# Transposing DMAs for two of the six transposes in the outer attention of a sandwich block on Trainium2

## The diff under test

Two of the six transposes of an iteration, `lnT` (of `o_lnx`) and `oT` (of `o_ob`), are taken out of PE's and ACT's programs. SyncE issues a transposing DMA from SBUF to SBUF for each instead. ACT waits for the DMA before it writes `o_lnx` anew, DVE before it writes `o_ob` anew (`normal`, first group of heads), and PE before the projection that reads the result. SyncE's loads of x, which stood in a row at the start, and its stores of the first residual are merged into one loop with them.

```diff
+    D_lnT, D_oT = [sem("D_lnT_0"), sem("D_lnT_1")], [sem("D_oT_0"), sem("D_oT_1")]
...
-    TURNS = {0: ("kT", 1), 2: ("oT", -1), 3: ("m1", 0), 5: ("lnT", 3), 6: ("m0", 1), 7: ("qT", 2)}
+    TURNS = {0: ("kT", 1), 3: ("m1", 0), 6: ("m0", 1), 7: ("qT", 2)}
     MAIN = [("q", 0, 2), ("q", 1, 2), ("k", 0, 2), ("k", 1, 2), ("o", 0, -1), ("o", 1, -1), ("v", 0, 1), ("v", 1, 1)]
...
-        sp.wait_ge(D_wO[1], 16)
-        load_x(2)
...
-        for t in range(NT):
-            sp.wait_ge(oG_x, t + 1)
-            if t >= 2:
-                sp.wait_ge(D_x1[t % 2], 16 * (t // 2))
-            sp.dma_start(d_x1[:, t * D:(t + 1) * D], xt(t)).then_inc(D_x1[t % 2], 16)
+
+        def turn(dst, src, signal):
+
+            sp.dma_start(bass.AP(dst, 0, [[D, 128], [128, 8], [1, 128]]), src[:], transpose=True).then_inc(signal, 16)
+
+        for it in ITS:
+            if ok(it - 1):
+                t = it - 1
+                sp.wait_ge(oV_o, 4 * t + 4)
+                if t:
+                    sp.wait_ge(oP_pj, pj_no["o", 1, t - 1] + 1)
+                turn(o_oT, o_ob, D_oT[t % 2])
+            if ok(it - 2):
+                t = it - 2
+                sp.wait_ge(oG_x, t + 1)
+                if t >= 2:
+                    sp.wait_ge(D_x1[t % 2], 16 * (t // 2))
+                sp.dma_start(d_x1[:, t * D:(t + 1) * D], xt(t)).then_inc(D_x1[t % 2], 16)
+            if ok(it + 3):
+                t = it + 3
+                sp.wait_ge(oA_ln, t + 1)
+                if t >= 3:
+                    sp.wait_ge(oP_pj, pj_no["v", 1, t - 3] + 1)
+                turn(o_lnT[t % 3], o_lnx, D_lnT[t % 2])
+            if it < 0:
+                sp.wait_ge(D_wO[it + 4], 16)
+                load_x(it + 5)
...
             if half == 0 and k == "q":
-                pe.wait_ge(*turned["lnT", t])
+                pe.wait_ge(D_lnT[t % 2], 16 * (t // 2 + 1))
             if half == 0 and k == "o":
-                pe.wait_ge(*turned["oT", t])
+                pe.wait_ge(D_oT[t % 2], 16 * (t // 2 + 1))
...
         def turned_out(k, t):
-            dst = {"lnT": o_lnT[t % 3], "oT": o_oT, "m0": mT[0], "m1": mT[1]}[k]
-            n = 128 if k in ("m0", "m1") else D
-            act.activation(dst[:], tbf[:, 0:n], AF.Identity)._wait_ge(oP_T, turn_no[k, t] + 1).then_inc(oA_T, 1)
+            act.activation(mT[k == "m1"][:], tbf[:, 0:128], AF.Identity)._wait_ge(oP_T, turn_no[k, t] + 1).then_inc(oA_T, 1)
...
                     if p == 3 and ok(it + 3):
+                        if it + 3:
+                            act.wait_ge(D_lnT[it % 2], 16 * ((it + 2) // 2 + 1))
                         act.activation(o_lnx[:], xt(it + 3), AF.Identity, bias=o_lnm, scale=o_lrs)._wait_ge(
...
         def normal(t, g):
+            if g == 0 and t:
+                dve.wait_ge(D_oT[(t - 1) % 2], 16 * ((t - 1) // 2 + 1))
```

More of the change, by code:

```diff
@@ L348, in sync_program @@
         load_x(1)
-        sp.wait_ge(D_wO[1], 16)
-        load_x(2)
[L351 to L359, removed]
-        for t in range(NT):
-            sp.wait_ge(oG_x, t + 1)
-            if t >= 2:
-                sp.wait_ge(D_x1[t % 2], 16 * (t // 2))
-            sp.dma_start(d_x1[:, t * D:(t + 1) * D], xt(t)).then_inc(D_x1[t % 2], 16)
+        def turn(dst, src, signal):
[22 more added lines that the diff above has]
+                load_x(it + 5)
+            if it == -1:
+                for t, n in ((m_low, "m_low"), (m_upi, "m_upi")):
+                    sp.dma_start(t[:], dram[n]).then_inc(D_const2, 16)
+                for l in range(2):
+                    for n, t in ((f"lng{l}", lng[l]), (f"lnb{l}", lnb[l]), (f"b1a{l}", b1a[l]), (f"b1g{l}", b1g[l])):
+                        sp.dma_start(t[:], dram[n]).then_inc(D_const2, 16)
         for l in range(2):
@@ L585, in turn @@
                 return
[L586 to L594, removed]
+            src = o_h[k == "kT"]
+            pe.wait_ge(oG_k if k == "kT" else oG_q, t + 1)
             for j in range(8):
```

## What the kernel has to compute

```python
# x: 8 x 2048 x 1024, one batch element per core
def outer(x):                       # 16 heads of 64, causal window of 256
    q = rmsnorm(x @ wq.T + bq); k = rmsnorm(x @ wk.T + bk); v = x @ wv.T + bv
    attn = softmax(mask(q @ k.T / 8))
    return (attn @ v) @ wo.T + bo
x = x + layernorm(outer(layernorm(x)))
x = x + layernorm(inner(layernorm(x)))  # two layers of local attention and a GEGLU FFN
```

## Where the time went without the edit

| | before |
|---|---|
| median time (3 runs) | 2327.98 us (2326.76 to 2328.99) |
| the profiled execution: its time, span of its slowest core | 2330.09 us, 2328.3 us |
| spans of the 8 cores | 2314.9 to 2328.3 us |
| PE busy over the span | 2032.1 us (87%) |
| 200 to 300 us: PE, DVE, ACT, POOL busy | 97.29, 59.41, 58.44, 60.47 us |
| 200 to 300 us: granted TensorE clock, DMA busy share | 1.00, 0.05 |
| chain of waits by engine | PE 64%, DVE 17%, POOL 8%, DMA 4% |

### Profiler output for the unedited kernel

How to read it: one execution, slowest core, us unless ns; L and a number is a source line. 1 busy time by engine, 2 the same in 40 slices (tenths; PEclk the granted TensorE clock), 3 DMA queues, 4 the chain that set the end, 5 groups by cost and what they waited for, 6 DMA issues and landing times.

```text
span 2328.3 us, 37998 instructions; the slowest of 8 cores (2314.9 to 2328.3 us)
## 1 busy us (share of the span) xinstructions
PE 2032.1 (87%) x14544; PEld 984.2 (42%) x14544; DVE 1068.0 (46%) x1971; ACT 839.4 (36%) x1313; POOL 841.2 (36%) x945
## 2 busy tenths in 40 slices
PE   3799999996689997499999999689996499999998
PEld 1345555543244443244444443244543244444443
DVE  1355555552487786321332111487776311333334
ACT  1356556654355554311121100355554211122211
POOL 3556666563776662100100000776662100101101
PEclk8899999998799999599999999799998699999999
DMA  9400000014700000245304450700000255305723
GB/s 172 130 10 20 19 19 20 19 30 90 129 8 8 9 4 10 46 73 80 69 10 73 73 85 10 121 8 8 9 4 10 46 77 81 63 28 107 156 60 105
DMA packets 78876, 122.24 MB, mean 53 GB/s; under 512 B 5788, under 2 KB 55580, under 8 KB 78704
## 3 DMA queue, kind: packets, MB, share of 16 engines
q0 software_dynamic: 62320, 81.22, 21.6%
q1 hardware_dynamic: 16384, 38.60, 5.2%
HBM read 167.47 MB, written 16.78 MB: 79 GB/s over the span
## 4 chain that ended last, share of the span: by engine, by line
PE 64%; DVE 17%; POOL 8%; DMA 4%; issue 3%; ACT 3%; DVEq 0%; POOLq 0%; ACTq 0%; SPq 0%
PE pJ L685 7%; PE pJ L902 6%; PE pX L902 6%; PE pJ L827 4%; DVE cols L1171 4%; PE pJ L886 3%; PE pJ L887 3%; PE pS L886 3%; PE tbf L887 3%; PE tr L886 3%; PE pX L886 3%; PE pS L887 3%; PE pX L887 3%; POOL cols L438 2%; DMA h2B<-x_sb 2%
## 5 line engine op out<-in xcount | busy, mean ns | idle before, releaser
L420 POOL DMA_DIRECT2D w1bf<-w1p x44 | 39.6, 900 | 578.2 <-PE tbf L887 504.3
L1009 ACT ACTIVATE i_pt<-pX 128x768 bf16<-128x768 f32 (+2 forms) x232 | 159.1, 686 | 244.5 <-PE pX L782 232.9
L1171 DVE TENSOR_REDUCE cols<-pS 128x2 f32<-128x768 f32 (+2 forms) x232 | 185.0, 797 | 89.3 <-PE pS L756 85.8
L1301 DVE SCALAR_TENSOR_TENSOR geglu<-pX,b1a_sb,gelu 128x512 bf16<-128x512 f32 x88 | 62.0, 746 | 262.4 <-PE pX L887 262.4
L1118 DVE TENSOR_REDUCE cols<-pS 128x2 f32<-128x768 f32 (+2 forms) x128 | 115.1, 899 | 136.9 <-PE pS L618 122.7
L902 PE MATMUL pJ<-w2bf,geglu 128*128 128x512 bf16 x704 | 159.8, 380 | 1.8 <-DVE x_sb L1315 1.8
L902 PE MATMUL pX<-w2bf,geglu 128*128 128x512 bf16 x704 | 159.8, 380 | 0.0
L886 PE MATMUL pJ<-ln2T,w1bf 128*128 128x512 bf16 x352 | 138.2, 392 | 8.0 <-DVE ln2T L1271 4.3
L1071 ACT ACTIVATE gelu<-pS,b1g_sb 128x512 f32<-128x512 f32 (+1 forms) x88 | 55.7, 683 | 243.3 <-PE pS L887 243.3
L887 PE MATMUL pJ<-ln2T,w1bf 128*128 128x512 bf16 x352 | 138.0, 392 | 0.0
L1301 DVE SCALAR_TENSOR_TENSOR geglu<-tr,b1a_sb,gelu 128x512 bf16<-128x512 f32 (+1 forms) x44 | 33.0, 750 | 221.2 <-PE tbf L887 221.2
(11 more groups left out here) (196 smaller groups left out, 4295.9 us busy)
## 6 DMA issues: line engine op xcount, KB each, us to landing
w1bf<-w1p POOLq DMA_DIRECT2D x40, 1024.0 KB, 8.2
w2bf<-w POOLq DMA_DIRECT2D x2, 5376.0 KB, 39.3
x_scratch<-x_sb SPq DMA_DIRECT2D x16, 512.0 KB, 2.6
x1b<-x_scratch SPq DMA_DIRECT2D x16, 512.0 KB, 4.9
h2B<-x_sb POOLq DMA_DIRECT2D x32, 254.0 KB, 2.6
out<-x_sb SPq DMA_DIRECT2D x15, 512.0 KB, 3.0
i_wqkv<-wqkv POOLq DMA_DIRECT2D x2, 3072.0 KB, 23.9
x_sb<-x SPq DMA_DIRECT2D x1, 4096.0 KB, 17.9
```

Source lines behind the costliest of these rows:

```text
L1009: act.activation(bass.AP(IB[e // NT].pt[n % 3], 0, [[768, 128], [384, 2], [1, w]]), bass.AP(pX, 0, [[1024, 128], [512, 2], [1, w]]), AF.Ex ...
L1171: dve.tensor_reduce(i_mxp[e % 2][u % 2][:, u // 2 * 2:u // 2 * 2 + 2], bass.AP(pS, 0, [[1024, 128], [512, 2], [1, w]]), AX.X, ALU.max)._wa ...
L1301: dve.scalar_tensor_tensor(gg[0:ow, ht * 1024 + half * 512:ht * 1024 + half * 512 + 512], HB[ht % 2][2 + half][0:ow, :], b1a[l][0:ow, ht:h ...
```

## On the chip

The edit cost 1.0% of the run time.

The kernel became slower: its time is 1.0101 times that of before (95% interval 1.0081 to 1.0120), about 2351 us (2350.66 to 2352.66) against 2328.22 us. The profiled execution took 2352.66 us, with a span of 2350.8 us on its slowest core. (In some executions the cores of one die run at a lower granted clock and take up to 2553.89 us; the ratio leaves these out.)

The account below looks back on a forecast made before the run. PE was taken to set the pace of the outer attention, busy 97.29 of 100 us. A gain of 0.45 us in each of 16 iterations, 7 us, gave 2321 us against 2328.22 before, range 2310 to 2385 us.

Parts of the forecast that it names:

- A set of transposes costs PE 0.45 us, and only oT's is gained: Outer attention iteration: each set costs PE 0.45 us; oT's is gained, lnT's becomes longer waiting for POOL's maxima at position 6.
- The DMA takes 3 to 6 us, just in time for the 6.8 us that o_ob stays unwritten: oT's transposing DMA: about 3 to 6 us for 256 KB, against 6.8 us until DVE writes o_ob anew.
- The rival: oT's DMA takes 9.2 us, 2.4 us too late in 15 iterations; kernel about 2364 us; slower by over 0.2%: 0.40.
- Sixteen equal iterations: Whole outer attention: the gain of 0.45 us per iteration counted 16 times, 7 us.
- lnT has over ten microseconds until its projection: lnT's transposing DMA: over ten microseconds are available before the projection that reads its result.

## Review

### Why the prediction was wrong

The prediction was 2321 us, faster, with 0.40 on slower; the kernel takes about 2351 us and is slower by 1.0%. The main cause: three of the 32 transposing DMAs run while large weight loads fill the DMA engines, and take 19.2 and 16.6 us (lnT of the first two tiles) and 26.0 us (oT of tile 13) to land instead of 3.1. With lnT of the first three and oT of the last three tiles back on PE and ACT, and the other 26 left to the DMA, the kernel took 2314.42 us, 13.7 us less than before.

The account by points of the traces (slowest cores): when the first projection of o begins, the changed kernel is 138.1 - 126.7 = 11.4 us late; when the first inner layer's weights are issued, 516.37 - 513.14 = 3.2 us late (8.2 us regained); when the inner layer begins, 605.5 - 579.0 = 26.5 us late (23.3 us lost); at the end 22.5 us.

- **A set of transposes costs PE 0.45 us, and only oT's is gained.** Right in the middle of the stage. An iteration went from 30.81 to 30.36 us, and PE's wait for POOL's maxima from 0.90 to 1.35 us, which swallows lnT's share.
- **The DMA takes 3 to 6 us, just in time for the 6.8 us that o_ob stays unwritten.** Right between the loads: 3.1 us at the median, and DVE doesn't wait there. The rival, a DMA of 9.2 us at 118 ns a packet with 1.6 us of fixed time, was wrong there: SyncE's queue has 33,792 packets more than before, for (7.5% x 2350.8 - 5.2% x 2328.3) x 16 = about 884 us more, 26 ns each. The 118 ns were those of packets of 38.60 MB / 16384 = 2.4 KB. The fixed time was near: 3.1 us less 66 packets of 26 ns on each engine leave 1.4 us. So the chance of 0.40 for a slower kernel was right in its sign by luck: it was priced as 2.4 us in each of 15 iterations, and the loss lay in three transposes.
- **Sixteen equal iterations.** This is the step that failed: the sum multiplied one iteration's gain, read near 270 us, by 16, and put the DMA's own time at nothing in all of them, since the times allowed for it were read there too. The page before already showed the DMA engines at least 90% busy in the first slice, and its list of issues had 3072 KB for each inner layer. The trace before had a direct sign as well: the residual store on SyncE's queue, for which the prediction took the median of 2.6 us, took 9.8 us where it ran beside the first inner layer's weights (issued at 520.3 us). In the first iterations lnT has no slack: PE has no other work until the first tile is turned, so nearly all of its 19.2 us lie on the path: the first projection began 42.45 - 25.71 = 16.7 us later. At the end oT's 6.8 us of slack stand against 26.0 us for tile 13. The store's row in the kernel before:

```profile
DMA to landing us min/median/max: 2.6/2.6/9.8
```

- **lnT has over ten microseconds until its projection.** True in the middle, false for the first tiles, where PE's first projection waited until 42.45 us. With lnT of the first three tiles on PE alone, it began by 24.5 us, and the kernel took 2339.57 us.
- **That the load is what delays oT** is shown from the other side: with the load held back until the last oT had landed, and all transposes left to DMA, oT took at most 4.7 us, and the end of the outer attention took 55.7 us instead of 82.4. The kernel still took 2344.35 us, since the load then came too late for PE and the start was nearly as late as in the changed kernel (136.8 against 138.1 us at the first projection of o).

The Trainium skill ("DMA: Bandwidth & Descriptors", section "Issuing engines are not separate DMA queues") says that DMAs started by different engines run on the same 16 DMA engines and interleave. The trace agrees, since oT on SyncE's queue landed after 26.0 us beside POOL's load, and after at most 4.7 us with that load held back. The same page of the Trainium skill, section "Queues, rings and completion order", says that a DMA engine takes turns between queues packet by packet. The trace agrees here too: from 524 to 540 us, while oT of tile 13 waits, the load's queue moved 835 packets and SyncE's 834 (packets, MB, share of 16 engines):

```profile
q0 software_dynamic: 835, 2.51, 95.4%
q1 hardware_dynamic: 834, 0.21, 10.0%
```

From these rows an estimate can be made. A transpose has 33,792 / 32 = 1056 packets, 66 on each engine. A packet of the load took 95.4% of 16 us on 16 engines, over 835, 292 ns; one of the transpose 31 ns. If each of the 66 waits for one packet of the load, that makes 66 x (292 + 31) ns = 21 us, near the measured 16.6 to 26.0 us. This fits the number of packets and not the bytes: in the kernel before, the store of 512 KB beside the same load took 9.8 us, and two such stores have 288 packets (SyncE's queue from 514 to 545 us, next row); the transpose of 256 KB with its 1056 took 26.0.

```profile
q1 hardware_dynamic: 288, 1.05, 8.7%
```

What stays open: with both ends on PE the kernel gained 13.7 us, where 12 or 13 iterations times 0.45 us explain 5 to 6. The table of points places 2 us ahead of the first projection of o, 8 us up to the weights' issue, and 2.5 us around the last tiles. Some of the surplus lies in the first iterations: the two that end at 133.96 and 165.82 us before took 30.90 and 31.86 us, and with both ends on PE 29.65 and 29.73 us, a gain of 3.4 us where 0.9 was counted. PE's wait at the end of the first of them was for ACT's eviction of lnT before (1.71 us) and for POOL's maxima with both ends on PE (1.01 us). No run tested what frees the time.

### What to carry to other kernels

Before work is moved to the DMA engines, ask of every instance, not of the middle one, what else the DMA engines carry at that moment: the slices of the profile with a full DMA row are the places where a transfer that is waited for may take five to eight times as long, as the three did here. A transfer in many small packets is best kept where no bulk load runs, and there the old path on PE may stay: the mix gave 0.9942 of the time, all by DMA 1.0101. Moving the bulk load away instead helps only if its own reader can wait.

### What the runs showed of the hardware

A transposing DMA of 128 x 1024 bf16 within SBUF took SyncE 1.23 us to issue and 3.1 us to land on quiet DMA engines; its packets cost 26 ns each, a fifth of what the mean 2.4 KB packet of the same queue cost. Beside the weight loads, with 155 to 173 GB/s moved in all, the same DMA took 16.6 to 26.0 us. While oT of tile 13 waited, the packets of the two queues went one for one, 835 to 834 in 16 us.

The granted clock also fell in the standstill: from 516 to 545 us, in which PE was busy 6.08 us, it was 0.68, and from 545 to 560 us, with PE busy 14.62 of 15 us, still 0.81; from 470 to 516 us it had been 1.00. In the kernel before it was 0.95 from 516 to 545 us, with PE busy 24.31 us, and 0.84 from 545 to 560, where PE was busy 11.24 us. (These are means over the two levels 1.2 and 2.4 GHz, 0.5 and 1.00.) The windows before and after the standstill, in the changed kernel:

```profile
470.00:516.00 46.00, 43.41 (x388) 21.96 (x383) 25.27 (x44) 23.28 (x33) 30.21 (x39) 1.00 0.13 24
...
545.00:560.00 15.00, 14.62 (x115) 7.00 (x116) 6.84 (x12) 5.58 (x9) 2.01 (x8) 0.81 0.17 35
```
